# The projection's contraction of 192 split as 128 + 64 instead of 96 + 96

## The chip, the cores and the metric

The kernel runs on one core of a Trainium2 chip. The metric is the device time of one execution in microseconds, the median of several runs. TensorE (PE) multiplies matrices into PSUM, VectorE (DVE), ScalarE (ACT) and GpSimd (POOL) work on vectors, and SyncE (SP) issues most of the transfers.

## What is computed

One block of a vision transformer on 16 images of 128x128x3. Each image is cut in 64 patches of 768 values, which are embedded to a width of 192, and one class row stands ahead of them:

```python
h   = concat(cls_tok, patches(x) @ W + b)               # (16, 65, 192)
w   = (layernorm(h) @ w_qkv).split into 12 heads of 64  # w_qkv: 192 x 768
n   = w / max(norm(w, over the tokens), 1e-12)
Pi  = softmax(sum(n * n, over the 64) * temp)           # over the tokens
Pn  = Pi / (sum(Pi) + 1e-8)
out = -(w * Pi) / (1 + sum(Pn * w * w, over the tokens))
h   = h + out @ w_out + b_out
```

A feed-forward part with ternary weights follows. Its threshold is the median of the weights' magnitudes, which the kernel finds by 31 rounds of counting. Everything here is float32, apart from masks and counts.

## The kernel before

All five engines run programs written out by hand, with a semaphore for each dependence. The tokens are handled in 8 tiles of 128 patches (two images each); the 16 class rows give the tile before them. What matters here is the projection to w: for each tile, 128 tokens of width 192 times a 192 x 768 matrix. Its contraction runs over the partitions of TensorE's array, which has 128, so it needs two parts.

Before, both parts have 96 (`HALF`). The normalized tile `hn` (tokens on the partitions) is turned by two transposes, one for each 96 columns (`turn_hn`, L433). ScalarE copies both results in one instruction into `hT_all`, 96 partitions x 2 parts x tokens (`copy_hT`, L724). `project` (L444) then makes, for each of the six chunks of 128 of the 768 columns, two matmuls that add into one place: 12 for a tile. Chunks 0 to 2 lie in the first of the two PSUM banks of `ps_w`, 3 to 5 in the second. A float32 matmul shows in the trace as two weight loads and two matmul records, so 12 matmuls are 24 passes. The weights `wqkv_sb` come in one transfer on SP's queue (L353), behind the patches of tiles 0 to 3 and ahead of those of tiles 4 to 7.

The order on TensorE is written out so that work fills the waits of the counting loop. A round of that loop goes: VectorE makes masks (L1136, L1138), TensorE counts them (`count`, L403), ScalarE adds up the signs of the rest (`signs_of`, L716) and copies the counts (`copy_part`, L722), TensorE makes the total (`total`, L411 to L413), VectorE tests it (`test`, L1120) and makes the next candidate (L1126).

In the front (rounds t = 0 to 7) each round of TensorE holds the embedding of later tiles (`embed`, L428), in rounds 2 to 4 a third of the projection of tile 0 (two chunks), in round 7 two thirds of tile 1's, then `count`, `turn_hn` and `total`. After round 7 come the logits of tile 0, the rest of tile 1's projection and the last turn. ScalarE does in each round the signs, the copy of the counts and `copy_hT`; at the start of the first attention step the last `copy_hT` stands ahead of the copy of the counts and of the exponentials.

Then come eight attention steps s = 0 to 7. In a step with four rounds of counting TensorE does: first count, chunk 1 of the projection of tile s+1, first total, chunks 2 to 4, second count, chunk 5, second total, part of the output product (`combine`, L505), the spreading of the probabilities (`spread`, L490) with the other two rounds between, the logits of tile s+1 (`logits`, L475, in tiles of 32 columns), and chunk 0 of tile s+2. ScalarE squares and copies the finished w out of `ps_w` (L751, L758), and VectorE weighs it (L1253, L1255). The feed-forward part follows, with turns of its own (L548; for the 16 class rows L550), and isn't touched.

Of the kernel before, what the change touches and what calls it, by code (L numbers as in the profile page):

```python
# [35 lines left out]
P = 128  # L36
# [3 lines left out]
D = 192  # L40
HALF = D // 2
HID = 768
C = HID // P
HEADS = 12
IPT = P // PATCHES
TILES = BATCH // IPT
# [19 lines left out]
PROJECT_0 = 2  # L66
# [9 lines left out]
def vit_block(nc, x_t, cls_tok, tok_w, rows3, w_qkv, temp_cols, w_out, ln1_gb, w1_flat, w1_t, b1,  # L76
# [3 lines left out]
    with ctx:  # L80
        def sb(name, shape, dt=F32):
            return ctx.enter_context(nc.sbuf_tensor(name, shape, dt))

        def pb(name, shape, dt=F32):
            return ctx.enter_context(nc.psum_tensor(name, shape, dt))

        def sem(name):
            return ctx.enter_context(nc.semaphore(name))
# [3 lines left out]
        tokw_sb = sb("tokw_sb", [P, C, D])  # L92
        rows3_sb = sb("rows3_sb", [P, 3, D])
        tokb_sb, bout_sb, b2_sb = (rows3_sb[:, i, :] for i in range(3))
        wqkv_sb = sb("wqkv_sb", [HALF, 2, HID])
        wout_sb = sb("wout_sb", [P, C, D])
        temp_rows_sb = sb("temp_rows_sb", [P, C, 32])
        ln1gb_sb = sb("ln1gb_sb", [HALF, 2, 2])
# [5 lines left out]
        ident = ri_sb[:, C, :]  # L104
# [6 lines left out]
        h0 = sb("h0", [P, TILES, D])  # L111
        h0c = sb("h0c", [BATCH, D])
        hn = sb("hn", [P, 2, D])
        hT_all = sb("hT_all", [HALF, 2, TILES * P + 1])
        st0 = sb("st0", [P, 2, 6])
        mv0 = sb("mv0", [P, 2, 2])
        rs0 = sb("rs0", [P, 2, 2])
# [12 lines left out]
        sp = sb("sp", [P, 2, 2])  # L130
# [54 lines left out]
        part = sb("part", [P, 4], F16)  # L185
# [14 lines left out]
        ps_w = pb("ps_w", [P, 2, 512])  # L200
# [17 lines left out]
        wqkv_in = sem("wqkv_in")  # L218
# [12 lines left out]
        hn_turned = sem("hn_turned")  # L231
        hT_ready = sem("hT_ready")
# [110 lines left out]
        @block.sync  # L343
        def _(sp):
            sp.dma_start(x_sb[:, 0], x_t[0]).then_inc(x_in[0], 16)
            sp.dma_start(flat[0], w1_flat).then_inc(flat_in[0], 16)
            sp.dma_start(x_sb[:, 1], x_t[1]).then_inc(x_in[1], 16)
            sp.dma_start(h0c[:], cls_tok.partition_broadcast(BATCH)).then_inc(row_in, 16)
            sp.dma_start(rows3_sb[:], rows3.partition_broadcast(P)).then_inc(row_in, 16)
            for t in range(2, TILES):  # L350
                sp.dma_start(x_sb[:, t], x_t[t]).then_inc(x_in[t], 16)
                if t == 3:
                    sp.dma_start(wqkv_sb[:], w_qkv).then_inc(wqkv_in, 16)  # L353
            sp.dma_start(wout_sb[:], w_out).then_inc(attn_in, 16)
            sp.dma_start(w1t_sb[:], w1_t).then_inc(ffn_in, 16)
            sp.dma_start(b1_rest, b1).then_inc(b1_in, 16)
            sp.dma_start(ln1gb_sb[:], ln1_gb).then_inc(ffn_in, 16)
            sp.dma_start(ln2gb_sb[:], ln2_gb).then_inc(ffn_in, 16)

            sp.wait_ge(b1_step, 5)  # L360
            for j in range(3):
                sp.dma_start(w1q[HALF + j:HALF + j + 1, 1, :], b1_parts[:, j, :]).then_inc(b1_in_w1q, 16)
            for i, (t, _, n) in enumerate(JOBS):
                sp.wait_ge(fin_step, 2 * (i + 1))
                if t == CLS:
                    sp.dma_start(out[:, 0, :], fin[0:n, i % 2, :]).then_inc(stored[i % 2], 16)
                else:
                    for b in range(IPT):
                        sp.dma_start(out[IPT * t + b, 1:SEQ, :],
                                     fin[PATCHES * b:PATCHES * (b + 1), i % 2, :]).then_inc(stored[i % 2], 16)  # L370
            for i in range(2):
                sp.wait_ge(stored[i], 16 * stores_before(i, NJ))

        def turn_bank(f):

            return ps_t if f % 2 == 0 else ps_b[:, 0, :]
# [19 lines left out]
        def _(pe):  # L396
# [36 lines left out]
            def turn_hn(f):  # L433

                n = BATCH if f == 0 else P
                pe.wait_ge(hn_ready, f + 1)
                if f >= 2:
                    pe.wait_ge(hT_ready, f - 1)
                for k in range(2):
                    last = nc.tensor.transpose(turn_bank(f)[0:HALF, k * P:k * P + n],  # L440
                                               hn[0:n, f % 2, k * HALF:(k + 1) * HALF], ident[0:n, 0:n])
                last.then_inc(hn_turned, 1)

            def project(t, cs):  # L444


                if cs[0] == 0:
                    pe.wait_ge(hT_ready, t + 2)
                    if t == 0:
                        pe.wait_ge(wqkv_in, 16)  # L450
                    else:
                        pe.wait_ge(w_copied, t)
                n = P + 1 if t == 0 else P
                at = t * P + (t > 0)
                for c in cs:
                    for k in range(2):
                        last = nc.tensor.matmul(ps_w[:, c // 3, (c % 3) * n:(c % 3 + 1) * n],  # L457
                                                wqkv_sb[:, k, c * P:(c + 1) * P], hT_all[:, k, at:at + n],
                                                start=(k == 0), stop=(k == 1))
                if cs[-1] == C - 1:  # L460
                    last.then_inc(w_done, 1)

            def logits(t):
# [143 lines left out]
            for t in range(TILES):  # L607
                if 1 <= t < TILES - 1:
                    embed(t + 1, range(2, C))
                if t + 2 < TILES:  # L610
                    embed(t + 2, range(0, 2))
                if PROJECT_0 <= t < PROJECT_0 + 3:
                    project(0, range(2 * (t - PROJECT_0), 2 * (t - PROJECT_0) + 2))
                elif t == TILES - 1:
                    project(1, range(0, 4))
                count(EARLY + t)
                turn_hn(t)
                total(EARLY + t)
            logits(0)
            project(1, range(4, C))  # L620
            turn_hn(TILES)

            for s in range(TILES):
                rr = rounds_of.get(s, {})
                ahead = s + 1 < TILES
                if s == 1:

                    pe.wait_ge(abs_done, 2)  # L630
                    pe.wait_ge(mask_ready, rr[0] + 1)
                    nc.tensor.matmul(asum_all, ones[:], asum[:], start=True, stop=True)
                if 0 in rr:
                    count(rr[0])
                if 2 <= s < TILES - 1:
                    project(s + 1, range(1, 2))
                if 0 in rr:
                    total(rr[0])
                if 1 <= s < TILES - 1:
                    project(s + 1, range(1 if s == 1 else 2, 5))  # L640
                if 1 in rr:
                    count(rr[1])
                if 1 <= s < TILES - 1:
                    project(s + 1, range(5, C))
                if 1 in rr:
                    total(rr[1])
                if s == LAST_ROUNDS + 1:
                    count(ROUNDS, both=True)
                early = 3 if rr else C
                if s >= 2:  # L650
                    combine(s - 2, range(0, early))
                if not ahead:
                    turn_yn(0)
                at = C - 1 if s == 1 else 1
                spread(s, range(0, at))
                if 2 in rr:
                    count(rr[2])
                spread(s, range(at, at + 1))
                if 2 in rr:
                    total(rr[2])  # L660
                if s == LAST_ROUNDS + 1:
                    total(ROUNDS, both=True)
                if at + 1 < C:
                    spread(s, range(at + 1, C))
                if s >= 2 and rr:
                    combine(s - 2, range(3, 4))
                if 3 in rr:
                    count(rr[3])
                if s >= 2 and rr:
                    combine(s - 2, range(4, 5))  # L670
                if 3 in rr:
                    total(rr[3])
                if s >= 2 and rr:
                    combine(s - 2, range(5, C))
                if ahead:
                    logits(s + 1)
                if s + 2 < TILES:
                    project(s + 2, range(0, 1))

            hidden(0)  # L680
            turn_yn(1)
# [18 lines left out]
        def _(act):  # L700
# [22 lines left out]

            def copy_hT(f):  # L724
                act.wait_ge(hn_turned, f + 1)
                src = turn_bank(f)[0:HALF, 0:2 * P].rearrange("p (k n) -> p k n", k=2)
                if f == 0:
                    nc.scalar.copy(hT_all[:, :, P:P + 1], src[:, :, 0:1]).then_inc(hT_ready, 1)
                else:
                    at = (f - 1) * P + (f > 1)  # L730
                    nc.scalar.copy(hT_all[:, :, at:at + P], src).then_inc(hT_ready, 1)

            def w_parts(t):

# [957 lines left out]
```

## Time and profile before

| | us |
|---|---|
| median of 3 runs | 202.11 (202.07 to 205.03) |
| the profiled execution | 204.15 |
| its span | 202.4 |
| TensorE busy in it | 160.6 (79%) |
| VectorE busy | 147.4 (73%) |
| ScalarE busy | 97.4 (48%) |
| GpSimd busy | 70.7 (35%) |
| projection's matmuls (L457, 192 records) busy | 32.8 |

Busy time of TensorE is counted with the pipeline's tail, so records of one stream overlap, and a busy engine is not one at its peak. The chain of waits starts at the last instruction and goes back to whatever released each one; an operation that isn't on it could take longer without a change of the time, up to its slack.

### The profile page before, as it was taken

How to read it: one execution, taken by the hardware profiler on the slowest of the kernel's cores; microseconds unless marked ns; L12 is line 12 of the kernel's file. 1: busy time of each engine (PE TensorE's matmuls, PEld its weight loads, DVE VectorE, ACT ScalarE, POOL GpSimd, SP SyncE). 2: the span in 40 equal slices, each digit the busy share in tenths (PEclk: the TensorE clock that was granted, in tenths of full speed). 3: DMA queues.
4: the chain of work that ended last, by engine and by line, in shares of the span. 5: the costliest groups of instructions: out<-in, count | busy, mean ns of one | idle time of the engine just before them, and what ended most of it. 6: DMA issues, size and time to landing. Idle time of an engine off the chain costs nothing.

```text
span 202.4 us, 4413 instructions
## 1 busy us (share of the span) xinstructions
PE 160.6 (79%) x1613; PEld 146.1 (72%) x1613; DVE 147.4 (73%) x452; ACT 97.4 (48%) x241; POOL 70.7 (35%) x154
## 2 busy tenths in 40 slices
PE   0847999986378969999999997651569899999980
PEld 0747999865268859988787887641569799997980
DVE  1444556686687997499999899987396578888561
ACT  2065645744765275568677614060069025574330
POOL 0011335466920013042323244300855255343652
PEclk9999999998555675599999997899589999999996
DMA  5799900000000000000000000000000000010001
GB/s 194 306 388 306 321 3 0 5 0 0 3 1 0 5 0 2 3 0 0 3 2 3 2 3 0 0 3 2 0 0 3 0 0 22 20 23 19 22 23 42
DMA packets 4392, 8.75 MB, mean 43 GB/s; under 512 B 1073, under 2 KB 2385, under 8 KB 4370
## 3 DMA queue, kind: packets, MB, share of 16 engines
q1 hardware_dynamic: 3506, 6.63, 10.3%
q10 hardware_dynamic: 864, 1.84, 2.5%
q8 instruction: 13, 0.21, 0.5%
q14 instruction: 9, 0.07, 0.1%
HBM read 7.66 MB, written 0.80 MB: 42 GB/s over the span
## 4 chain that ended last, share of the span: by engine, by line
PE 45%; DVE 28%; issue 11%; POOL 6%; DMA 5%; ACT 2%; ACTq 0%; DVEq 0%; POOLq 0%
PE ps_w L457 5%; DMA w2f_sb<-in_w_t 5%; PE ps_b L575 4%; PE ps_t L593 4%; PE ps_o L593 4%; PE ps_c L403 4%; PE ps_w L575 3%; PE ps_b L428 3%; PE ps_l L428 3%; PE ps_o L505 3%; DVE wp L1253 3%; PE ps_b L490 3%; DVE cmask L1138 2%; DVE cmask L1136 2%; DVE ds L1266 2%
## 5 line engine op out<-in xcount | busy, mean ns | idle before, releaser
L457 PE MATMUL ps_w<-hT_all,wqkv_sb 96*128 96x128 f32 (+1 forms) x192 | 32.8, 324 | 0.0
L457 PEld LDWEIGHTS ps_w<-hT_all,wqkv_sb 96*128 96x128 f32 x192 | 28.4, 226 | 0.8 <-issue 0.3
L403 PEld LDWEIGHTS ps_c<-twos_bf,cmask 128*128 128x128 bf16 x359 | 13.2, 101 | 18.2 <-DVE cmask L1138 11.4
L403 PE MATMUL ps_c<-twos_bf,cmask 128*128 128x1 bf16 x359 | 14.2, 166 | 13.7 <-DVE cmask L1138 8.6
L505 PE MATMUL ps_o<-wout_sb,oT 128*128 128x192 f32 x96 | 21.5, 365 | 1.0 <-DVE h L1281 1.0
L716 ACT ACTIVATE signs<-hi,cand 128x896 bf16<-128x896 uint16 x15 | 15.6, 1043 | 7.8 <-DVE cand L1126 7.3
L490 PE MATMUL ps_b<-pi,ri_sb 128*128 128x132 f32 x96 | 18.1, 333 | 1.5 <-DVE pi L1242 1.5
L716 ACT ACTIVATE signs<-lo,cand 128x896 bf16<-128x896 uint16 x16 | 16.6, 1036 | 5.2 <-DVE cand L1126 4.3
L1120 DVE TENSOR_SCALAR rise<-ps_c,qs 128x2 f32<-128x2 f32 x31 | 6.6, 214 | 17.0 <-PE ps_c L413 16.5
L505 PEld LDWEIGHTS ps_o<-wout_sb,oT 128*128 128x128 f32 x96 | 17.1, 209 | 1.1 <-issue 1.1
L490 PEld LDWEIGHTS ps_b<-pi,ri_sb 128*128 128x128 f32 x96 | 15.8, 233 | 1.8 <-DVE pi L1242 1.7
L928 POOL TENSOR_TENSOR att<-ds,inv_sum 128x12 f32<-128x12 f32 x8 | 1.7, 210 | 43.5 <-DVE ds L1266 43.5
L575 PE MATMUL ps_w<-y_parts,w1q 96*128 96x128 bf16 (+3 forms) x144 | 10.9, 243 | 6.4 <-POOL y_parts L956 6.4
L575 PEld LDWEIGHTS ps_w<-y_parts,w1q 96*128 96x128 bf16 (+1 forms) x144 | 10.3, 109 | 6.6 <-issue 6.6
L428 PE MATMUL ps_o<-tokw_sb,x_sb 128*128 128x192 f32 x36 | 9.4, 418 | 5.7 <-DMA x_sb<-in_x_t 5.7
L941 POOL TENSOR_TENSOR oT<-wp,att 128x768 f32<-128x768 f32 x8 | 12.2, 1530 | 3.8 <-DVE att L1273 3.8
L792 ACT ACTIVATE yT<-ps_l,gb_s 96x128 f32<-96x128 f32 x8 | 3.2, 448 | 21.1 <-PE ps_l L548 21.1
L899 POOL TENSOR_SCALAR rs<-mv 128x1 f32<-128x1 f32 (+1 forms) x9 | 3.6, 403 | 26.8 <-DVE mv L1172 26.8
L428 PEld LDWEIGHTS ps_o<-tokw_sb,x_sb 128*128 128x128 f32 x36 | 8.2, 254 | 5.7 <-issue 5.7
L1435 DVE TENSOR_REDUCE gsum<-glsq 128x128 f32<-128x768 f32 (+1 forms) x8 | 11.8, 1475 | 0.0
L722 ACT CAST part<-ps_c 128x2 f16<-128x2 f32 x32 | 5.1, 161 | 13.7 <-PE ps_c L403 13.4
L593 PE MATMUL ps_t<-w2g,gl 128*128 128x193 f32 x60 | 11.0, 332 | 0.0
(201 smaller groups left out, 415.2 us busy)
## 6 DMA issues: line engine op xcount, KB each, us to landing
x_sb<-in_x_t SPq DMA_DIRECT2D x8, 384.0 KB, 13.3
out<-fin SPq DMA_DIRECT2D x16, 48.0 KB, 2.0
tokw_sb<-in_tok_w ACTq DMA_DIRECT2D x1, 576.0 KB, 4.7
w1f_sb<-in_w_flat SPq DMA_DIRECT2D x1, 576.0 KB, 8.3
w2f_sb<-in_w_t ACTq DMA_DIRECT2D x1, 576.0 KB, 9.4
wqkv_sb<-in_w_qkv SPq DMA_DIRECT2D x1, 576.0 KB, 13.9
wout_sb<-in_w_out SPq DMA_DIRECT2D x1, 576.0 KB, 16.3
w1t_sb<-in_w_t SPq DMA_DIRECT2D x1, 576.0 KB, 16.3
```

The costliest lines, as they stand in the source:

```text
L403: last = nc.tensor.matmul(cnt_part[:, m:m + 1], cmask[:, m, k * P:(k + 1) * P], twos_bf[:, both:both + 1], start=(k == 0), stop=(k == chun ...
L428: last = nc.tensor.matmul(dst, x_sb[:, t, k, :], tokw_sb[:, k, :], start=(k == 0), stop=(k == C - 1))
L457: last = nc.tensor.matmul(ps_w[:, c // 3, (c % 3) * n:(c % 3 + 1) * n], wqkv_sb[:, k, c * P:(c + 1) * P], hT_all[:, k, at:at + n], start=( ...
L490: last = nc.tensor.matmul(ps_b[:, c // 3, (c % 3) * 2 * (SEQ + 1):(c % 3 + 1) * 2 * (SEQ + 1)], hrows_sb[:, c, :], pi[:, :, :].rearrange(" ...
L505: last = nc.tensor.matmul(ps_o[:, 0:D], oT[:, t % 2, c, :], wout_sb[:, c, :], start=(c == 0), stop=(c == C - 1))
L575: last = nc.tensor.matmul(hidden_bank(t)[:, c // 3, (c % 3) * n:(c % 3 + 1) * n], w1q[0:rows, k, c * P:(c + 1) * P], y_parts[0:rows, t % 2 ...
L593: nc.tensor.matmul(dst[0:n, 0:D + 1], gl[:, ht % 2, c, at:at + n], w2g[:, c, :], start=(c == 0), stop=(c == C - 1))
L716: nc.scalar.activation(signs[:], keys[:, 1, ONES_COLS:], ACT.Sign, bias=cand[:, 1:2], scale=-1.0, accum_out=part[:, 1:2])
L941: nc.gpsimd.tensor_tensor(dst, src[:, :, 0:PATCHES], att[:, 2, :].unsqueeze(2).to_broadcast([P, 12, PATCHES]), ALU.mult)\
L1120: nc.vector.tensor_scalar(rise[:], cnt_all, col(8), step(r), ALU.is_le, ALU.mult)\
L1253: nc.vector.tensor_tensor(wp[:, t % 2], w_s[:, t % 2], spread_view()[:, :, :, 0:SEQ], ALU.mult)\
L1435: nc.vector.tensor_reduce(gsum[:, t % 2, 0:n], glsq[:, t % 2, :, 0:n].rearrange("p c n -> p n c"), AX.X, ALU.add).then_inc(gsum_ready, 1)
```

## The change

The contraction is split as 128 + 64. The first 128 of the width fill the array's height. The remaining 64 are laid twice, on partitions 0 to 63 and 64 to 127, once for each of the two PSUM banks: the lower half of the array works for chunk c into the first bank, the upper for chunk 3 + c into the second. So each three matmul places (pair, full, full) make two chunks. A tile has 12 matmuls as before: 6 of full height and 6 of half, in 3 pairs.

The steps are counted as 9 for a tile (pair, full for bank 0, full for bank 1, for c = 0 to 2) and spread over the same places of TensorE's order. `turn_hn` transposes 128 and 64 columns; `copy_hT` makes three copies, the last two with the same 64 rows to both halves of the partitions. The weights come in four transfers, of which two bring the same 64 rows.

```diff
@@ buffers
-        wqkv_sb = sb("wqkv_sb", [HALF, 2, HID])
+        wqkv_sb = sb("wqkv_sb", [P, 2, HID])
-        hT_all = sb("hT_all", [HALF, 2, TILES * P + 1])
+        hT_all = sb("hT_all", [P, 2, TILES * P + 1])
@@ SyncE
-                    sp.dma_start(wqkv_sb[:], w_qkv).then_inc(wqkv_in, 16)
+                    sp.dma_start(wqkv_sb[0:HALF, 0, :], w_qkv[:, 0, :]).then_inc(wqkv_in, 16)
+                    sp.dma_start(wqkv_sb[HALF:P, 0, :], w_qkv[0:P - HALF, 1, :]).then_inc(wqkv_in, 16)
+                    for k in range(2):
+                        sp.dma_start(wqkv_sb[k * (D - P):(k + 1) * (D - P), 1, :], w_qkv[P - HALF:HALF, 1, :])\
+                            .then_inc(wqkv_in, 16)
@@ TensorE, turn_hn
-                for k in range(2):
-                    last = nc.tensor.transpose(turn_bank(f)[0:HALF, k * P:k * P + n],
-                                               hn[0:n, f % 2, k * HALF:(k + 1) * HALF], ident[0:n, 0:n])
-                last.then_inc(hn_turned, 1)
+                nc.tensor.transpose(turn_bank(f)[:, 0:n], hn[0:n, f % 2, 0:P], ident[0:n, 0:n])
+                nc.tensor.transpose(turn_bank(f)[0:D - P, P:P + n], hn[0:n, f % 2, P:D], ident[0:n, 0:n])\
+                    .then_inc(hn_turned, 1)
@@ TensorE, project
-                for c in cs:
-                    for k in range(2):
-                        last = nc.tensor.matmul(ps_w[:, c // 3, (c % 3) * n:(c % 3 + 1) * n],
-                                                wqkv_sb[:, k, c * P:(c + 1) * P], hT_all[:, k, at:at + n],
-                                                start=(k == 0), stop=(k == 1))
+                for i in steps:
+                    c, part = i // 3, i % 3
+                    if part == 0:
+                        for k in range(2):
+                            half = slice(k * (D - P), (k + 1) * (D - P))
+                            nc.tensor.matmul(ps_w[:, k, c * n:(c + 1) * n],
+                                             wqkv_sb[half, 1, (3 * k + c) * P:(3 * k + c + 1) * P],
+                                             hT_all[half, 1, at:at + n], start=True, stop=False)
+                    else:
+                        k = part - 1
+                        last = nc.tensor.matmul(ps_w[:, k, c * n:(c + 1) * n],
+                                                wqkv_sb[:, 0, (3 * k + c) * P:(3 * k + c + 1) * P],
+                                                hT_all[:, 0, at:at + n], start=False, stop=True)
@@ TensorE, the order: the calls of project
-                    project(0, range(2 * (t - PROJECT_0), 2 * (t - PROJECT_0) + 2))
+                    project(0, range(3 * (t - PROJECT_0), 3 * (t - PROJECT_0) + 3))
-                    project(1, range(0, 4))
+                    project(1, range(0, 6))
-            project(1, range(4, C))
+            project(1, range(6, 9))
-                    project(s + 1, range(1, 2))
+                    project(s + 1, range(2, 4))
-                    project(s + 1, range(1 if s == 1 else 2, 5))
+                    project(s + 1, range(2 if s == 1 else 4, 8))
-                    project(s + 1, range(5, C))
+                    project(s + 1, range(8, 9))
-                    project(s + 2, range(0, 1))
+                    project(s + 2, range(0, 2))
@@ ScalarE, copy_hT
-                    nc.scalar.copy(hT_all[:, :, at:at + P], src).then_inc(hT_ready, 1)
+                nc.scalar.copy(hT_all[:, 0, at:at + n], turn_bank(f)[:, 0:n])
+                nc.scalar.copy(hT_all[0:D - P, 1, at:at + n], rest)
+                nc.scalar.copy(hT_all[D - P:P, 1, at:at + n], rest).then_inc(hT_ready, 1)
```

## Rows read from the trace of the kernel before

**Rows 1.** The page: TensorE's granted clock in 40 slices of the span, tenths.

```profile
PEclk9999999998555675599999997899589999999996
```

**Rows 2.** Busy time by stage; first the stretch and its length, then each engine.

```profile
29.60:33.30 3.70, 3.70 (x38) 3.45 (x38) 2.15 (x9) 1.67 (x4) 1.64 (x3) 1.00 0.00 0
...
74.30:86.50 12.20, 12.20 (x107) 11.64 (x105) 8.04 (x30) 6.90 (x20) 2.33 (x4) 0.50 0.01 2
...
98.60:108.90 10.30, 9.64 (x129) 8.21 (x128) 10.03 (x37) 7.61 (x22) 3.09 (x6) 1.00 0.01 2
```

**Rows 3.** Timeline of full-clock attention steps: start, length in us, engine, line, operation.

```profile
93.39 0.14 ACT L722 CAST part<-ps_c 128x2 f16<-128x2 f32 x1
...
93.59 0.18 PE L411 MATMUL ps_c<-half_n,ones_bf 128*128 128x2 bf16 x1
...
100.96 0.18 PE L411 MATMUL ps_c<-half_n,ones_bf 128*128 128x2 bf16 x1 [0.16 <-ACT part L722]
...
101.93 0.20 DVE L1120 TENSOR_SCALAR rise<-ps_c,qs 128x2 f32<-128x2 f32 x1
...
103.13 0.43 PE L403 MATMUL ps_c<-twos_bf,cmask 128*128 128x1 bf16 x11 [0.49 <-DVE cmask L1138]
```

**Rows 4.** The chain of waits in the front: start, length in us, what.

```profile
27.54 0.65 PE ps_b L428 x4
28.19 0.89 PE ps_w L457 x8
...
31.88 0.89 PE ps_w L457 x8
...
50.03 0.68 PE ps_t L440 x2
...
50.73 0.37 ACT hT_all L731
```

**Rows 5.** Timeline of TensorE in the half-clock attention step.

```profile
77.78 2.91 PE L457 MATMUL ps_w<-hT_all,wqkv_sb 96*128 96x128 f32 x12
...
80.48 0.48 PE L403 MATMUL ps_c<-twos_bf,cmask 128*128 128x1 bf16 x11
```

**Rows 6.** Timeline of TensorE around logits: all, then the last and what follows.

```profile
98.62 0.65 PE L475 MATMUL ps_l<-wsq,invm 128*32 128x65 f32 x24
...
99.05 0.22 PE L475 MATMUL ps_l<-wsq,invm 128*32 128x65 f32 x1
99.20 0.38 PE L457 MATMUL ps_w<-hT_all,wqkv_sb 96*128 96x128 f32 x1
```

**Rows 7.** Instructions that touch `hT_all`: count, duration in ns (min/median/max), starts, forms.

```profile
L457 PE MATMUL ps_w<-hT_all,wqkv_sb x192: 272/275/582, 28.0 to 121.1; 96*128 96x128 f32 x168, 96*128 96x129 f32 x24
L731 ACT COPY hT_all<-ps_b x4: 370/370/371, 25.9 to 47.6; 96x256 f32<-96x256 f32 x4
...
L728 ACT COPY hT_all<-ps_t x1: 158/158/158, 21.3 to 21.3; 96x2 f32<-96x2 f32 x1
```

**Rows 8.** Timeline of TensorE at the feed-forward turn that has class rows.

```profile
169.31 0.32 PE L548 MATMUL ps_c<-ri_sb,yn 128*96 128x128 f32 x1
169.55 0.21 PE L550 MATMUL ps_c<-ri_sb,ync 16*96 16x16 f32 x1
169.70 0.31 PE L548 MATMUL ps_c<-ri_sb,yn 128*96 128x128 f32 x1
```

**Rows 9.** Timeline of ScalarE in the front, behind a copy to `hT_all`.

```profile
30.44 1.04 ACT L716 ACTIVATE signs<-hi,cand 128x896 bf16<-128x896 uint16 x1 [0.43 <-DVE cand L1126]
```

**Rows 10.** Timeline of SP's queue: issues.

```profile
4.49 0.56 SPq L353 DMA_DIRECT2D wqkv_sb<-in_w_qkv  x1
5.09 2.76 SPq L351 DMA_DIRECT2D x_sb<-in_x_t  x4
```

**Rows 11.** The page, transfers: issues, KB each, median us from issue to landing.

```profile
wqkv_sb<-in_w_qkv SPq DMA_DIRECT2D x1, 576.0 KB, 13.9
```

**Rows 12.** Transfers of the patches `x_sb`.

```profile
DMA to landing us min/median/max: 4.9/13.3/15.3
```

More of the change, by code:

```diff
@@ L438, in turn_hn, with project @@
                     pe.wait_ge(hT_ready, f - 1)
-                for k in range(2):
-                    last = nc.tensor.transpose(turn_bank(f)[0:HALF, k * P:k * P + n],
-                                               hn[0:n, f % 2, k * HALF:(k + 1) * HALF], ident[0:n, 0:n])
-                last.then_inc(hn_turned, 1)
-            def project(t, cs):
-                if cs[0] == 0:
+                nc.tensor.transpose(turn_bank(f)[:, 0:n], hn[0:n, f % 2, 0:P], ident[0:n, 0:n])
+                nc.tensor.transpose(turn_bank(f)[0:D - P, P:P + n], hn[0:n, f % 2, P:D], ident[0:n, 0:n])\
+                    .then_inc(hn_turned, 1)
+            def project(t, steps):
+                if steps[0] == 0:
                     pe.wait_ge(hT_ready, t + 2)
                     if t == 0:
-                        pe.wait_ge(wqkv_in, 16)
+                        pe.wait_ge(wqkv_in, 64)
                     else:
@@ L454, in project @@
                 at = t * P + (t > 0)
-                for c in cs:
-                    for k in range(2):
-                        last = nc.tensor.matmul(ps_w[:, c // 3, (c % 3) * n:(c % 3 + 1) * n],
-                                                wqkv_sb[:, k, c * P:(c + 1) * P], hT_all[:, k, at:at + n],
-                                                start=(k == 0), stop=(k == 1))
-                if cs[-1] == C - 1:
+                for i in steps:
[11 more added lines that the diff above has]
+                                                hT_all[:, 0, at:at + n], start=False, stop=True)
+                if steps[-1] == 8:
                     last.then_inc(w_done, 1)
@@ L725, in copy_hT @@
                 act.wait_ge(hn_turned, f + 1)
[L726 to L730, printed above, removed]
-                    nc.scalar.copy(hT_all[:, :, at:at + P], src).then_inc(hT_ready, 1)
+                n = 1 if f == 0 else P
+                at = P if f == 0 else (f - 1) * P + (f > 1)
+                rest = turn_bank(f)[0:D - P, P:P + n]
+                nc.scalar.copy(hT_all[:, 0, at:at + n], turn_bank(f)[:, 0:n])
+                nc.scalar.copy(hT_all[0:D - P, 1, at:at + n], rest)
+                nc.scalar.copy(hT_all[D - P:P, 1, at:at + n], rest).then_inc(hT_ready, 1)
             def w_parts(t):
```

## The prediction

> **What bounds the kernel now.** I read the page first, then the busy time by stage, then the timeline of the stages where the projection runs, then the chain of waits, and last single matmuls around a change of tile shape.
>
> The page shows where TensorE's clock is granted in full (2.4 GHz) and where at half (1.2 GHz): the longest low stretch goes from about 50 to 86 us [rows 1]. No engine bounds the whole, so the change has to be priced stage by stage, and the table by stage shows three kinds of place [rows 2]. In the front (29.6 to 33.3 us) TensorE is busy for 3.70 of 3.70 us at full clock: bound by TensorE. In the attention step at 74.3 to 86.5 us it is busy for 12.20 of 12.20 at half clock: bound by TensorE again. In the same step at full clock (98.6 to 108.9) VectorE is busy for 10.03 of 10.30, and TensorE waits 0.49 us for a mask [rows 3]: bound by VectorE and the counting loop.
>
> The chain through the front shows the projection itself on it: eight passes in 0.89 us, once in a round of 3.69 us (28.19 to 31.88) [rows 4]. At the end of the front the turn of the last tile and its copy by ScalarE (0.37 us) follow each other on the chain [rows 4].
>
> **What a pass and a change of tile shape cost.** A float32 matmul shows as two records, passes. Eight passes of 129 columns take 0.89 us, so one takes 0.111 us at full clock [rows 4]. At half clock twelve take from 77.78 to the count at 80.48: 0.22 us each [rows 5].
>
> The change makes two thirds of the matmul slots full height and fills the third with pairs of half height. No half-height matmul runs before. Nearest are the logits, which are 32 columns wide, four tiles side by side. Their 24 passes start from 98.62 to 99.05, 0.018 us apart [rows 6], where a pass of 65 columns alone would take 65/129 of 0.111 = 0.056 us. So separate parts of the array work at once, three deep. I take it that a pair takes two passes and not four; the bounds are two and four.
>
> What speaks against the change is the price of going from one shape to the other. From the logits back to the projection, the last logits pass starts at 99.05 and the first projection pass at 99.20, 0.15 later instead of 0.056, and this one lasts 0.38 us where the median one lasts 0.275 [rows 6, 7]. That is 0.10 + 0.10 = 0.20 us for one crossing: the array runs empty, then the weights load with nothing to hide them. Rows of 16 partitions show that a height counts as a shape too. At 169.31 a full turn starts, at 169.55 one of 16 rows, at 169.70 a full one again [rows 8]: 0.24 us for a pass that costs about 0.11, so 0.13 for a crossing with narrower weights. I take 0.20 at full clock; at half clock only the load doubles, so 0.30 (an estimate from the two halves of those 0.20). The lower bound is nothing, if 64 rows of 128 don't count as another shape.
>
> The Trainium skill, "TensorEngine Tiling (Array Packing)", section Key Properties, states this as a rule: "Changing tiling mode (not just tile) drains the TensorE". The trace agrees with that rule, with 0.20 and 0.13 us a crossing; the sum by it would be the 203.8 below, and without it the 200.5 of the first rival.
>
> **The change part by part.**
>
> *The projection in the front* (tile 0, one third of the width in each of three rounds, on the chain): eight passes of 0.111 become two for the pair and four full ones, 0.67 us, and two crossings of 0.20. That is 1.07 for 0.89, +0.18, three times: +0.5 us. The bounds are -0.22 each (no crossing) and +0.40 each (no pairing).
>
> *The turns.* Two transposes of 96 columns become one of 128 and one of 64, the second narrow enough to be another shape. Its crossings (0.13 each, in and out) partly replace waiting, since the total behind the turn also waits for ScalarE's copy of the counts. I take +0.1 for each of the five rounds in which the turn is on the chain: +0.5; bounds nothing and 5 x 0.26 = +1.3. In the later rounds the chain goes over GpSimd and VectorE, and TensorE waits.
>
> *The copies on ScalarE.* One copy of 256 columns (370 ns) becomes three of 128. With 158 ns for 2 columns and 370 for 256 [rows 7] one of 128 takes 264 ns. Three take 0.79 at most, less where they overlap: +0.35, bounds +0.2 and +0.42. Behind the copy on ScalarE stands the next round's pass over the signs, which waits 0.43 us for VectorE's candidate anyway [rows 9], so in the front this is free. If that cover were gone it would cost 0.35 in each of eight rounds. For the last tile it is not free: the copy is on the chain [rows 4], and the first step's copy of counts and exponentials are queued behind it. There the turn, at half clock, adds two crossings of 0.13 too: +0.6 us.
>
> *The projection at half clock* (the step at 74.3 us): 24 passes become 18, 6 x 0.22 = -1.3 us. Five crossings come on top (the one after the logits is there already): pair to full, full to pair, pair to the total, full to pair, pair to full, 5 x 0.30 = +1.5. Some of it meets waits for VectorE: +0.1, bounds -1.3 and +1.5.
>
> *The same at full clock* (the steps from 88.5): before the first count +0.2, before the first total +0.3. But the test behind that total starts at 101.93, while the total is issued at 100.96 [rows 3]: 0.9 us of cover, while VectorE weighs. The twelve passes before the second count become eight with two crossings, and that count waits 0.49 us for its mask [rows 3]. The last four become two, a gain of up to 0.22, but the total behind them waits for ScalarE's copy of the counts, which ends at 93.53 where the total starts at 93.59 [rows 3]: nothing. Without the cover each step would cost 0.3. Tile 1's projection and the last tile's (24 passes) lie where TensorE waits for others: nothing.
>
> *The transfers.* One transfer of the weights becomes four, 576 KB become 768. It is issued at 4.49 in 0.56 us [rows 10] and lands 13.9 later [rows 11]. Three more issues of 0.56 move the patches of tiles 4 to 7, and all behind them on SP's queue, by 1.7 us; a third more bytes is at most a third of 13.9, 4.6 more. The weights land at the latest at 18.4 + 6.3 = 24.7 and are read at 28.19 [rows 4]. The first moved patches, issued at 5.09 [rows 10], land 15.3 later at the slowest [rows 12], so by 26.7, and are read at 27.54 [rows 4]; each next one has 3.69 us more. Hidden, with under 1 us to spare at that bound; past it every us counts in full.
>
> **Sum:** 0.5 + 0.5 + 0.6 + 0.1 = +1.7 us. The profiled execution took 204.15 us (span 202.4 and 1.75 around it), 2.0 above the median of the runs; it would become 205.9, and the median 202.11 becomes 203.8.
>
> **The rivals.**
>
> *No price for a crossing between 64 and 128 rows or columns.* Then the front gains 3 x 0.22, the half-clock step 1.3, the turns cost nothing, and the last copy costs 0.35: -1.6, 200.5 us. For it: only shapes of 32 columns and 16 rows are shown. Against it: both cost.
>
> *Slower: the pairs don't overlap.* The change then doesn't do what it says. The passes stay 24 for each tile and all crossings are added: front 3 x 0.40 = 1.2, turns 0.5, last tile 0.6, half-clock step 1.5, the full-clock steps 0.15 each for two: +4.1, 206.2 us. It decides when a pair takes more than about three passes. Against it are the logits' three at once [rows 6].
>
> *The low stretches of the clock move.* The step at half clock takes 12.2 us and at full clock 10.3 [rows 2]. Were it granted in full, 1.9 would come back: 201.9. Were one more such step at half clock, 205.7. For it: at 74 to 86 us the engine is busy throughout and yet granted half [rows 1, 2], so it can flip either way when the work before it shifts by a microsecond.
>
> **How the numbers follow.** The forecast (crossings and overlap, clock where it was) has 0.58, no crossings 0.14, no overlap 0.13, the clock 0.15, half on each side. The predicted time is the first, 203.8. The range is 200.5 to 206.0: below it lies half of the first rival, above it about half of the second and a little of the forecast's upper bounds. About 2% is what a measurement of this kernel can tell from no change, 198.1 to 206.2. Faster than that would need more than twice the gain of the first rival: 0.02. Slower: half of the second rival and 0.03 of upper bounds together, 0.09. Within: 0.89.
>
> **What the changed profile would show.** The crossing: a projection round in the front takes 1.07 us on the chain, and the weights of the full halves start loading 0.1 us after the pair's last pass instead of beside it. The overlap: the pair's four passes start in two bunches. The turn: the total behind it starts later by 0.1. The copies: three of about 264 ns, and the exponentials of the first step 0.6 us later after the normalized tile. The full-clock steps keep their 10.3 us. I am wrong if the front rounds get shorter than 3.69 us (no crossing price), if one takes over 4.1 (no overlap), or if the time moves by more than 1 us from the sum while the rounds are as said (the clock).

## The result and the profile after

The changed kernel was timed in three series, each beside the kernel before on the same chip. Medians in microseconds:

| series | before | after | ratio, 95% interval |
|---|---|---|---|
| first (20 runs each) | 203.69 | 204.50 | 1.0067 [1.0039, 1.0096] |
| second (23 and 12) | 204.49 | 203.92 | 0.9981 [0.9941, 1.0022] |
| third (17 and 12) | 204.09 | 204.81 | 1.0028 [0.9986, 1.0071] |

The ratios leave out runs more than 1.5% above the fastest of their kernel in the series (three of the kernel before in the first, six in the second, one of the changed kernel in the third), so they differ from the ratios of the medians, 1.0040, 0.9972 and 1.0035. By the ratios the change costs between about nothing and 0.7%, and the means of all runs of the three series differ by 0.3 us: no change by 2%, as forecast. Single executions of either kernel lie between 202 and 206 us, in part because the low stretches of TensorE's clock lie elsewhere in each (mean granted clock 0.84 to 0.91); the 202.11 on which the prediction stood was at the low end. A difference of half a microsecond is therefore read from the trace, step by step, and not from the medians. The profiled execution took 204.62 us with a span of 202.7, against 204.15 and 202.4: +0.39 at the last operation that both traces share.

The clock and the three stages of [rows 1] and [rows 2], in the changed kernel: the page's line, then the table by stage (stretch, length, then busy us and instructions of PE, PEld, DVE, ACT, POOL, then the granted clock, the DMA engines' share and GB/s).

```profile
PEclk9999999999657975599999999979589999999996
```

```profile
29.80:33.70 3.90, 3.90 (x38) 3.26 (x36) 2.15 (x9) 2.01 (x7) 1.65 (x3) 1.00 0.00 0
74.60:86.90 12.30, 12.05 (x106) 10.42 (x107) 8.22 (x30) 6.92 (x21) 2.34 (x4) 0.51 0.01 2
99.20:109.40 10.20, 9.67 (x129) 7.75 (x128) 9.93 (x37) 7.74 (x22) 3.09 (x6) 1.00 0.01 3
```

TensorE is still busy throughout in the front round, in the half-clock step at 74.6 still in all but 0.25 us, and VectorE still bounds the full-clock step. The chain of waits through two front rounds (start, length, what), for [rows 4]:

```profile
28.31 0.42 PE ps_w L462 x4
28.74 0.64 PE ps_w L467 x4
29.63 0.17 PE ps_t L443
29.80 0.11 PE ps_t L444
...
32.17 0.42 PE ps_w L462 x4
```

A third of tile 0's projection takes 0.42 + 0.64 = 1.06 us where it took 0.89, and the round 32.17 - 28.31 = 3.86 where it took 3.69. The turn takes 0.17 + 0.11 = 0.28. TensorE and its weight loads inside that third, by the timeline:

```profile
28.24 0.49 PE L462 MATMUL ps_w<-hT_all,wqkv_sb 64*128 64x129 f32 x4
28.67 0.71 PE L467 MATMUL ps_w<-hT_all,wqkv_sb 128*128 128x129 f32 x4
```

```profile
28.24 0.30 PEld L462 LDWEIGHTS ps_w<-hT_all,wqkv_sb 64*128 64x128 f32 x4 [0.23 <-issue]
28.66 0.52 PEld L467 LDWEIGHTS ps_w<-hT_all,wqkv_sb 128*128 128x128 f32 x4
```

The pair's four passes start in two bunches, at 28.24 and 28.46, so its halves do work at once. The weights of the full matmuls start loading only at 28.66, 0.4 us behind the pair's first and 0.20 behind the start of its last pass, and their first matmul is put at 28.67: the load is no longer hidden, while in a stream of one shape it starts together with the pass ahead. That is the crossing.

The copies of the tile, all instructions that touch `hT_all` on ScalarE for the tiles (count, ns min/median/max, starts, forms), for [rows 7]:

```profile
L739 ACT COPY hT_all<-ps_b x4: 266/268/318, 26.1 to 48.3; 128x128 f32<-128x128 f32 x4
...
L741 ACT COPY hT_all<-ps_b x4: 258/259/259, 26.5 to 48.7; 64x128 f32<-64x128 f32 x4
```

**Where the time went.** The delay of the changed kernel at the test of each round of counting, read off both timelines: +0.12 us at 26.2, ahead of any projection, then +0.29, +0.46, +0.63 behind the three thirds of the projection, +1.12 at 40.4, back to +0.67 at 44.2, +0.95 at 51.9 (the last tile), +0.73 from 55.4 to 74.7, +1.34 at 78.1 and +0.76 at 82.1 within the half-clock step, +0.75 to +0.77 through all full-clock steps to 114.6, +0.55 at the weighing at 119.3, +0.38 at 148.5 and +0.39 at the end. So the three thirds are most of what lasts, three delays come and go, and a gain that I had not expected takes some back.

The traces of the second and third series are two more executions of the same kernel, and they repeat these steps to within 0.05 us: +0.17 for each third, +0.48 and back, +0.22 and back at the last tile, +0.61 and back in the half-clock step, -0.22 at the end of the steps. From the test at 26.2 to the weighing the three executions lose 0.43, 0.45 and 0.92 us against the one of before; in the third, two places where the clock was still low (at 26.9 and 86 to 88.6 us) cost more than in the others, +0.42 for +0.17 in the first third and +0.29 for at most 0.07 behind 87 us.

The first round that comes and goes, the crowded one, lies at 37 to 41 us. The chain of the changed kernel there:

```profile
37.66 0.27 ACT hT_all L739
37.93 0.15 ACT hT_all L740
...
38.10 0.26 ACT hT_all L741
...
38.55 0.78 ACT wsq L761 x2
39.33 0.76 ACT w_s L768 x2
40.08 1.02 ACT signs L726 x2
...
41.21 0.18 PE ps_c L415
```

From the turn to the total everything is ScalarE's: the three copies (0.68 us where one took 0.37), the copies of w and its squares, the signs, the copy of the counts. In the kernel before this stretch was led by GpSimd instead, whose chain (the same columns) ran on to 42.70:

```profile
41.13 0.45 POOL w_s L918
...
42.13 0.57 POOL rs L901
```

One test comes 0.49 later, and the next, which waits for GpSimd, gets nearly all of it back.

The half-clock step, TensorE by the timeline, for [rows 5]:

```profile
76.03 0.80 PE L462 MATMUL ps_w<-hT_all,wqkv_sb 64*128 64x128 f32 x4
...
77.34 0.48 PE L407 MATMUL ps_c<-twos_bf,cmask 128*128 128x1 bf16 x11
...
78.39 0.80 PE L462 MATMUL ps_w<-hT_all,wqkv_sb 64*128 64x128 f32 x4
```

Closer, the pair's last two records and the two of the full matmul behind them:

```profile
76.40 0.42 PE L462 MATMUL ps_w<-hT_all,wqkv_sb 64*128 64x128 f32 x2
76.76 0.58 PE L467 MATMUL ps_w<-hT_all,wqkv_sb 128*128 128x128 f32 x1
...
77.13 0.42 PE L467 MATMUL ps_w<-hT_all,wqkv_sb 128*128 128x128 f32 x1
```

Inside a stream passes start 0.21 us apart here. From the pair's last pass (76.41) to the next it is 0.35, and from there to the one behind 0.37: 0.14 + 0.16 = 0.30 for this crossing. At full clock the two parts were 0.09 and 0.10. The crossing from a pair to the total is cheaper: 0.40 us from the pair's last pass to the total's second matmul, 0.29 from a full pass in the kernel before, so 0.11. The first test is later by 0.6 here and the second earlier by 0.6, since a pair moved ahead of the first total; the three rounds of the step take 11.01 us in place of 10.98.

The gain is in the last step with counting. The chain before, then after:

```profile
113.89 0.57 PE ps_w L457 x4
...
114.48 0.82 ACT wsq L751
```

```profile
114.66 0.34 PE ps_w L467 x2
...
115.03 0.82 ACT wsq L761
```

Behind the second count only the last part of a projection is left, and ScalarE's squares and VectorE's norms wait for it. It was four passes in 0.57 and is two in 0.34.

### The profile page after: what moved, and what is told of

Its sections match the earlier page's. It is cut to its first block, busy times and chain, and to the rows that moved or that the text cites. A ratio compares the mean times of both kernels' runs of the same rounds, so it can differ in the third digit from the quotient of the medians.

```text
span 202.7 us, 4434 instructions
## 1 busy us (share of the span) xinstructions
PE 158.5 (78%) x1613; PEld 138.9 (69%) x1613; DVE 147.4 (73%) x452; ACT 100.9 (50%) x259; POOL 70.8 (35%) x154
## 4 chain that ended last, share of the span: by engine, by line
PE 46%; DVE 25%; issue 11%; ACT 6%; POOL 5%; DMA 5%; ACTq 0%; DVEq 0%; POOLq 0%
PE ps_o L515 5%; DMA w2f_sb<-in_w_t 5%; PE ps_b L585 4%; PE ps_t L603 4%; PE ps_o L603 4%; PE ps_w L585 3%; PE ps_l L432 3%; PE ps_b L432 3%; PE ps_c L407 3%; PE ps_w L467 3%; PE ps_b L500 3%; DVE wp L1263 3%; DVE cmask L1148 2%; PE ps_w L462 2%; DVE ds L1276 2%
## 5 line engine op out<-in xcount | busy, mean ns | idle before, releaser
L467 PE MATMUL ps_w<-hT_all,wqkv_sb 128*128 128x128 f32 (+1 forms) x96 | 20.9, 329 | 0.0
L515 PEld LDWEIGHTS ps_o<-wout_sb,oT 128*128 128x128 f32 x96 | 17.7, 215 | 1.1 <-issue 1.1
L500 PE MATMUL ps_b<-pi,ri_sb 128*128 128x132 f32 x96 | 16.9, 317 | 1.0 <-DVE pi L1252 1.0
L467 PEld LDWEIGHTS ps_w<-hT_all,wqkv_sb 128*128 128x128 f32 x96 | 14.4, 205 | 2.6 <-issue 0.4
L500 PEld LDWEIGHTS ps_b<-pi,ri_sb 128*128 128x128 f32 x96 | 14.4, 216 | 1.3 <-DVE pi L1252 1.3
L462 PE MATMUL ps_w<-hT_all,wqkv_sb 64*128 64x128 f32 (+1 forms) x96 | 12.7, 345 | 0.0
```

What stands on the lines that cost most here:

```text
L462: nc.tensor.matmul(ps_w[:, k, c * n:(c + 1) * n], wqkv_sb[half, 1, (3 * k + c) * P:(3 * k + c + 1) * P], hT_all[half, 1, at:at + n], start ...
L467: last = nc.tensor.matmul(ps_w[:, k, c * n:(c + 1) * n], wqkv_sb[:, 0, (3 * k + c) * P:(3 * k + c + 1) * P], hT_all[:, 0, at:at + n], star ...
L500: last = nc.tensor.matmul(ps_b[:, c // 3, (c % 3) * 2 * (SEQ + 1):(c % 3 + 1) * 2 * (SEQ + 1)], hrows_sb[:, c, :], pi[:, :, :].rearrange(" ...
L515: last = nc.tensor.matmul(ps_o[:, 0:D], oT[:, t % 2, c, :], wout_sb[:, c, :], start=(c == 0), stop=(c == C - 1))
```

## The experiments

Lengths of two stretches, between the starts of the same tests (VectorE's `rise`) in each kernel's timeline, in us. The clock is at one level throughout both, but for the values marked *.

| kernel | three front rounds (26.17 to 37.24 before) | three rounds at half clock (74.69 to 85.67 before) |
|---|---|---|
| before | 11.07 | 10.98 |
| after | 11.58 | 11.01 |
| after, second series | 11.58 | 11.01 |
| after, third series | 11.83 * | 11.01 |
| e1_serial, pairs can't overlap | 12.23 | 12.27 |
| e8_nocross, no crossings | 10.38 | 9.70 |
| e5_alt, three crossings a tile | 11.49 | 10.59 |
| e3_copies, before + copies | 11.07 | 10.98 |
| e4_dup, after with one copy | 11.57 | 10.32 * |
| e7_front, four crossings for tile 0 | 11.34 * | 10.33 * |
| e7_second, the same kernel again | 11.09 | 10.60 |

(* partly at the other level: the first 0.5 us of e4_dup's step and the last 0.8 of e7_front's at full clock, the first 0.34 of the front rounds of e7_front and of the third series at half.)

**Do the pairs overlap?** Theory: they do, and what they gain goes to the crossings. Rival: the passes don't overlap (the prediction's second rival).

```diff
 for k in range(2):
-    half = slice(k * (D - P), (k + 1) * (D - P))
+    half = slice(0, D - P)
```

> The changed kernel, but both matmuls of a pair work on rows 0 to 63 of the array (both read the lower copy of the 64 rows), so that they can't overlap; nothing else differs and the result is the same. If the pair gains because its two halves work at once: two passes more of 0.111 us in each pair, so the front rounds go from 3.86 to about 4.08 us (3 x 0.22 = +0.66 at the end of the front), the half-clock step loses 6 x 0.22 = 1.3 us, and the time is 1.5 to 2.0 us above the changed kernel's 204.5. If the pairs' overlap is worth nothing there (the drains alone set the time): front rounds stay at 3.86 and the time within 0.5 us of the changed kernel's.

Measured: 207.79 us, ratio 1.0197 [1.0116, 1.0277]. The chain in the front:

```profile
27.03 0.64 PE ps_w L462 x4
27.67 0.64 PE ps_w L467 x4
...
31.11 0.64 PE ps_w L462 x4
```

The pair takes 0.64 in place of 0.42, +0.22, two passes; the round is 31.11 - 27.03 = 4.08, as expected, and the half-clock step +1.26 where 1.3 was. So the pair does overlap in the changed kernel, and the rival falls. The time rose by more than the 2 us expected. In its profiled execution two rounds from 47.98 on took 9.45 us that take 7.79 in the changed kernel, with the clock low in all of them and only in parts of them there; how much of that is the pairs and how much the clock isn't separated.

**What do the crossings cost?** Each pair is replaced by one full matmul, so that the passes stay as many and no shape changes; the second bank's share of the 64 columns is left out.

```diff
-for k in range(2):
-    half = slice(k * (D - P), (k + 1) * (D - P))
-    nc.tensor.matmul(ps_w[:, k, c * n:(c + 1) * n],
-                     wqkv_sb[half, 1, (3 * k + c) * P:(3 * k + c + 1) * P],
-                     hT_all[half, 1, at:at + n], start=True, stop=False)
+nc.tensor.matmul(ps_w[:, 0, c * n:(c + 1) * n], wqkv_sb[:, 1, c * P:(c + 1) * P],
+                 hT_all[:, 1, at:at + n], start=True, stop=False)
...
-                hT_all[:, 0, at:at + n], start=False, stop=True)
+                hT_all[:, 0, at:at + n], start=(k == 1), stop=True)
```

> The changed kernel with each pair replaced by one matmul of full height (128 rows) into the first bank; the 64 columns' share of the second bank is left out, so that the output isn't the reference's. The pair's two passes a slot stay, if the pair does overlap, and every change between 64 and 128 rows is gone. It measures the price of the crossings by taking them away, and nothing else of the change. If two crossings cost what the front rounds say (3.86 - 3.69 + 2 x 0.111 = 0.39 us): front rounds of 3.47 us, 3 x 0.39 = 1.2 us less at the end of the front, the half-clock step 1.2 to 1.5 us shorter than the changed kernel's, and a time 2.0 to 2.7 us below the changed kernel's. If the pair's passes don't fully overlap and the crossings are cheap: front rounds between 3.6 and 3.86.

Measured: 201.54 us, ratio 0.9889 [0.9827, 0.9950].

```profile
26.91 0.22 PE ps_w L460 x2
27.13 0.45 PE ps_w L465 x4
...
30.37 0.22 PE ps_w L460 x2
```

Six passes take 0.67 us, the round 30.37 - 26.91 = 3.46. The changed kernel's 3.86 is therefore 0.40 for two crossings, 0.20 each, and both shares show: pair 0.42 for 0.22, full 0.64 for 0.45. At half clock 11.01 - 9.70 = 1.31 us go with the five crossings, 0.26 on average; four of 0.30 and one of 0.11, as read from the records above, give the same 1.31. Without crossings the change would have gained 1.28 us in that step (six passes of 0.21), and it pays 1.31 back. The full-clock steps take 10.37 us here as in both kernels: nothing is won there by 24 passes becoming 18.

**Fewer crossings, same matmuls.** In the middle chunk the full matmuls come first and the pair last, so that pairs stand beside pairs.

```diff
-c, part = i // 3, i % 3
+c, part = i // 3, i % 3 if i // 3 != 1 else (i + 1) % 3
...
```

> The changed kernel with the order of the matmuls within the middle chunk turned round: pair, full, full, then full, full, pair, then pair, full, full. Pairs follow pairs, so that a tile has three crossings instead of five; the same matmuls, the same result. If a crossing costs 0.2 us at full clock and 0.3 at half: the half-clock step gets shorter by 2 x 0.3 = 0.6, the front stays the same but for 0.1 (its thirds are bounded by other work), time -0.5 to -0.8 us against the changed kernel. If what the pairs cost is not the crossing but their own passes: no change (within 0.2).

Measured: 204.26 us, ratio 1.0011 [0.9969, 1.0053]; the interval reaches that of the change in its first series, so the time doesn't settle the expected 0.5 to 0.8 us.

```profile
77.22 0.77 PE L467 MATMUL ps_w<-hT_all,wqkv_sb 128*128 128x128 f32 x2
77.93 1.23 PE L462 MATMUL ps_w<-hT_all,wqkv_sb 64*128 64x128 f32 x8
79.08 0.79 PE L467 MATMUL ps_w<-hT_all,wqkv_sb 128*128 128x128 f32 x2
```

Two pairs together take 79.08 - 77.93 = 1.15 us, where one takes 0.73. The half-clock step is 0.42 shorter, where 0.6 was expected: of the two crossings that go, one is that into the total, and 0.30 + 0.11 = 0.41. It is the crossings, then, and not the pairs' own passes.

**Tile 0 with four crossings in place of six.** On top of e5_alt:

```diff
+order = (1, 2, 0, 3, 4, 5, 7, 8, 6) if t == 0 else (0, 1, 2, 4, 5, 3, 6, 7, 8)
...
-project(0, range(3 * (t - PROJECT_0), 3 * (t - PROJECT_0) + 3))
+project(0, (range(0, 2), range(2, 6), range(6, 9))[t - PROJECT_0])
```

> The order of e5_alt for tiles 1 to 7, and for tile 0 the order full, full | pair, pair, full, full | full, full, pair in its three rounds of the front; the same matmuls, the same result. Tile 0 then has four crossings instead of six. If each costs 0.2 us: the three front rounds together take 11.2 us instead of 11.6 (11.07 in the kernel before), and the time is 0.3 to 0.5 us below e5_alt's. If the first of them, with only two full matmuls, is no longer bound by TensorE, its gain of up to 0.4 us is lost there and the three rounds take 11.3 to 11.5. Either way the time is within 0.5% of the kernel before.

> The order with four crossings for tile 0 and three for each other tile once more, beside the changed kernel. By the path of single executions it is 0.7 to 0.9 us below the changed kernel at 115 us, so a ratio 0.003 to 0.005 below that one's in the same call, and between 0.996 and 1.001 to the kernel before. If the clock's stretches decide, the two differ by less than their intervals or the other way round.

Measured: 203.97 us beside 204.49 of before, ratio 0.9972 [0.9935, 1.0009]; once more 203.57 beside 204.09, ratio 0.9899 [0.9808, 0.9991]. That second ratio rests on two of the six runs, one of them at 200.52; the ratio of the medians is 0.9975 both times. The changed kernel in that second series had 204.81, a ratio of medians of 1.0035 to the kernel before, so this order is 0.006 below it, where 0.003 to 0.005 was expected. The chain of the middle round in the first trace:

```profile
32.53 0.65 PE ps_w L464 x8
33.18 0.64 PE ps_w L469 x4
```

Two pairs and two full matmuls take 1.29 us. The three rounds take 11.34, of which the first 0.34 us ran at half clock; in the second trace, at full clock throughout, they take 11.09, where 11.2 was expected and the kernel before takes 11.07. Between the tests at 26.2 and 114.6 this order gains 0.30 us on the kernel before in the first trace, in whose half-clock step the last 0.8 us ran at full clock, and 0.17 in the second; the medians are 0.5 below it both times. That it is slower is unlikely; whether it is faster by some tenths of a per cent is not settled by these runs. Of the versions that compute everything it has the lowest ratios.

**The copies alone.** In the kernel before:

```diff
...
-nc.scalar.copy(hT_all[:, :, at:at + P], src).then_inc(hT_ready, 1)
+nc.scalar.copy(hT_all[:, 0, at:at + n], src[:, 0, 0:n])
+nc.scalar.copy(hT_twice[:, f, 0:n], src[:, 1, 0:n])
+nc.scalar.copy(hT_all[:, 1, at:at + n], src[:, 1, 0:n]).then_inc(hT_ready, 1)
```

> The kernel before with its one copy of the turned tile made in three (the two parts and the second part once more to a scratch place; the result is the same); TensorE's work is as before. It takes the third part of the change alone. If the copies cost as predicted: nothing in the front, +0.3 us for the last tile, time +0.3. If ScalarE is on the path already in the round between the fourth and fifth copy, where copies of w and squares of the class rows queue behind it: +0.4 us at the next test of the counting loop, most of it given back in the rounds after, +0.3 for the last tile, time +0.2 to +0.7. The front rounds with a projection stay at 3.69 us in both.

Measured: 204.09 us, ratio 1.0008 [0.9968, 1.0048]. Front rounds unchanged at 3.69. Tests of VectorE behind the crowded round:

```profile
38.08 0.22 DVE L1121 TENSOR_SCALAR rise<-ps_c,qs 128x2 f32<-128x2 f32 x1 [0.86 <-PE ps_c L414]
...
41.42 0.22 DVE L1121 TENSOR_SCALAR rise<-ps_c,qs 128x2 f32<-128x2 f32 x1 [0.74 <-PE ps_c L414]
...
44.78 0.21 DVE L1121 TENSOR_SCALAR rise<-ps_c,qs 128x2 f32<-128x2 f32 x1
```

The crowded round takes 41.42 - 38.08 = 3.34 in place of 3.12, +0.22, and the next 3.36 in place of 3.80. So the copies do lengthen that round, as the second theory has it, though by half of what it expected; and all of it is given back. From the test at 44.78 to the one at 86.31 its distance to the kernel before stays within 0.05 us, the last tile's copies included.

**The changed kernel with one copy.** `hn` holds its 64 columns twice (VectorE normalizes in two operations), and one copy of 256 does.

```diff
...
-rest = turn_bank(f)[0:D - P, P:P + n]
-nc.scalar.copy(hT_all[:, 0, at:at + n], turn_bank(f)[:, 0:n])
-nc.scalar.copy(hT_all[0:D - P, 1, at:at + n], rest)
-nc.scalar.copy(hT_all[D - P:P, 1, at:at + n], rest).then_inc(hT_ready, 1)
+src = turn_bank(f)[:, 0:2 * P].rearrange("p (k n) -> p k n", k=2)
+nc.scalar.copy(hT_all[:, :, at:at + n], src[:, :, 0:n]).then_inc(hT_ready, 1)
...
+for cols, part in ((slice(0, D), src), (slice(D, 2 * P), src[:, P:D])):
```

> The changed kernel, but the normalized tile holds its last 64 columns twice (one more VectorE operation in each normalization), is turned by two full transposes of 128 columns, and copied by one instruction of 256 columns as in the kernel before. The result is the same. It takes the extra copies away and keeps the pairs. If the copies cost 0.3 to 0.5 us where ScalarE is on the path: the bump between the fourth and fifth turn goes (test 8 at about +0.6 instead of +1.12 us against the kernel before) and the time falls by 0.3 to 0.5 against the changed kernel's. If they cost nothing that lasts: the time stays within 0.2 us. If a transpose of 64 columns had drained the array, the turns would be shorter here by 0.1 us or more each; if not they stay at 0.26 to 0.28. The front rounds stay at 3.86.

Measured: 205.40 us, ratio 1.0068 [1.0020, 1.0115], no gain. The chain, from the crowded round on, and its turn:

```profile
28.16 0.17 PE ps_t L443
28.33 0.11 PE ps_t L444
...
37.73 0.61 POOL rs L909
...
38.37 0.61 DVE hn L1196 x2
...
39.05 0.59 POOL h L918
```

The crowded round takes 3.16 in place of 3.61, so the delay goes with the copies, as expected. But the next takes 4.17 in place of 3.36 (3.80 in the kernel before): the second normalization (0.61 for two where one took 0.39) stands in GpSimd's chain, ahead of its next tile, and then once more ahead of VectorE's norms. A cost off the path was traded for one on it. The profiled execution was the fastest of the ten, 203.54 us, so its trace shows where a cost arose and not all that the median lost. The turn with two full transposes takes the same 0.17 + 0.11 us.

**The change again.** The same kernel, in two more series; the times are in the table at the top.

> The changed kernel as it is, beside the others on the same chip: 0.4 to 1.0% above the kernel before.

> The changed kernel once more, since its two intervals so far, 1.0039 to 1.0096 and 0.9941 to 1.0022, don't overlap. If the path decides (+0.4 to +0.8 us in single executions): 1.002 to 1.004. If the clock's stretches decide from one series of runs to the next: anywhere from 0.995 to 1.010.

The expectation for the second series failed: it came out 0.2% below the kernel before. The third lies where the path puts it, but its interval is too wide to tell. The mean of the three ratios is 1.0025, 0.5 us, near the 0.4 that two of the three traces lose on the path up to 119 us. One series alone would have said 1.4 us slower, another 0.4 faster.

## Why the prediction was right, point by point

The forecast was +1.7 us, 203.8, and no change by 2%. Measured were +0.5 by the three ratios and +0.4 by the trace; the three medians of 203.9 to 204.8 are near the forecast time, but by luck, because the 202.11 that it starts from was low. As a change the sum is 1.2 us too high, with the rounds as said. The prediction had put down such a gap, of over 1 us, to the clock; by the traces it is two terms that were too large, the turns and the last tile, and a gain that was put at nothing.

- **The projection in the front: right.** +0.18 three times was forecast, +0.17 three times came. Both terms hold on their own: two passes for a pair (e1_serial) and 0.20 a crossing (e8_nocross), which had been read off the logits [rows 6].
- **The half-clock step: right.** +0.1 forecast, +0.03 came, as the difference of 1.28 gained and 1.31 paid. Four of the five crossings cost the 0.30 that was said; the one into the total cost 0.11 and had been counted with 0.30 too. The reason for the 0.30 was not right: both halves of the 0.20 grow at half clock (0.09 to 0.14, 0.10 to 0.16), where only the load was to double.
- **The full-clock steps and the transfers: right.** Every step from 88 to 114 us keeps its length to 0.02, with VectorE's chain as the bound. TensorE waits for no transfer in the front.
- **The turns: the term that was mis-sized.** +0.1 in each of five rounds was forecast, since a transpose of 64 columns was taken for another shape by the 16 rows of [rows 8]. It isn't one: 0.28 us against 0.26, and two full transposes take the same (e4_dup). The bound "nothing" was the right one, and 0.5 us of the sum falls away. The Trainium skill, "TensorEngine Tiling (Array Packing)", section Key Properties, says that a change of tiling mode drains the array. The runs agree with that for 64 against 128 rows, 0.20 us each; a transpose's narrower output alone was no such change here.
- **The copies in the front: the reason failed, the end was right.** I had called them free behind a wait for VectorE's candidate [rows 9]. That cover is gone in the round in which the copies of w share ScalarE, and the test there is 0.49 late. What makes them free is the next round, which waits for GpSimd.
- **The last tile: a cover was overlooked.** +0.6 was forecast; +0.26 stood at its first test and +0.04 behind its round. The copies did add their 0.31 on the chain. But no crossings came on top (0.26 of the 0.6), and that turn ran at full clock in this execution and at half in that of before (0.45 against 0.68). In e7_second, which has the same turn and copies and ran it at half clock, +0.47 stood at the test, and nothing behind the round either. What takes it back is VectorE's next candidate, here in the kernel before and in e7_second:

```profile
51.49 1.63 POOL L964 TENSOR_TENSOR glsq<-glsq,gl 1x768 f32<-1x768 f32 x1
...
52.12 1.02 DVE L1126 TENSOR_TENSOR cand<-base,rise 128x2 f32<-128x2 f32 x1
```

```profile
51.58 1.63 POOL L976 TENSOR_TENSOR glsq<-glsq,gl 1x768 f32<-1x768 f32 x1
...
52.68 0.55 DVE L1138 TENSOR_TENSOR cand<-base,rise 128x2 f32<-128x2 f32 x1
```

  A candidate has two columns and takes 0.14 to 0.21 us elsewhere, beside shorter GpSimd operations too. Here it ends 0.02 us behind GpSimd's operation, whenever it starts: 53.14 behind 53.12, 53.23 behind 53.21, and in the same way in all eleven traces. So a later test costs nothing as long as that operation still runs. That one holds up the other is read from these ends; no run takes it away.
- **The last counting step: missed.** I gave the two passes fewer behind the last count nothing, as the total there waits for ScalarE. But in the last such step it is w, and not the count, for which the chain waits: -0.21, -0.22 in both other executions of the changed kernel, and -0.17 to -0.23 in every trace of an experiment that keeps the new split. The kernel with only the copies has nothing there.
- **Left open: -0.17 between 132 and 148 us.** The other two executions of the changed kernel have -0.37 and -0.18, and in e3_copies, which changes nothing there, the same stretch is 0.44 longer; so it goes at least partly with the executions. I did not separate it.

The three rivals, each against the kernel before in its own series: without a price for the crossing the time would have been about that of e8_nocross, 2.3 us less by the ratio, where 1.6 less was said; without the overlap that of e1_serial, 4.0 us more, where 4.1 was said, though part of that run's loss is the clock; and the clock's stretches did move, by more from one execution to the next than the change is worth.

## What to carry to other kernels

A contraction that is packed better saves passes and pays for each change of tile shape; here six passes saved (1.3 us at half clock) stood against five crossings (1.3 us), so count the crossings first, and put matmuls of one shape side by side. Saved passes count only in the stages where TensorE sets the end: 18 passes in place of 24 left the steps bound by VectorE as long as they were. A delay on one engine is lost where the next operation ends with another engine's anyway, as at the last tile. And a stage's last piece deserves a look of its own, for others may wait for just that one.

## What the hardware showed that I had not expected

The crossing does not double at half clock: 0.20 us became 0.30 between float32 passes, while a pass went from 0.11 to 0.21. A transpose into 64 columns is no change of shape (0.17 + 0.11 us, as with two of 128), while 64 rows are one. VectorE's two-column candidate, 0.14 to 0.21 us elsewhere, took 0.36 to 1.05 beside the longer GpSimd operations (0.8 to 1.7 us) behind the last tile's test, and ended with them; why is not shown.

A larger thing in these traces is no part of the change: when the clock rises at the start. The same eight embedding matmuls, in the kernel before and in e5_alt:

```profile
21.38 2.91 PE L428 MATMUL ps_l<-tokw_sb,x_sb 128*128 128x192 f32 x8
```

```profile
21.70 1.55 PE L432 MATMUL ps_l<-tokw_sb,x_sb 128*128 128x192 f32 x8
```

The second ran at nearly twice the speed, and by the next test that execution was 1.7 us further (2.94 for 4.61 between the same two tests). That the first ran at half clock is read from its speed: the page shows 9s there for both, so its clock line doesn't tell them apart at the start; that of e3_copies, as slow there as the kernel before, does show the low stretch:

```profile
PEclk9975599999755575589999997899589999999996
```
